# Graph layers: reordered ends of the first and second layer, with the last columns of one score row made on the chip

## What was changed

At the end of the first layer, GpSimd makes `xw + b0 * root` and PE adds it to the sums by a matmul with the identity, so that ScalarE evacuates with a Relu and VectorE has one pass less over each group. The order of VectorE, ScalarE, PE and the DMA queue over the four groups is written out anew: the feature copies stand behind the scalings, ten matmuls without a use stand ahead of the first transposes, the self scores use two banks instead of four, and the features four instead of two. The two exponentials stand ahead of the last copies. The last 1024 columns of the first head's row (`s_row[0]`) come from a matmul with a weight repeated over 128 columns and from two ScalarE copies, and no longer from memory, where three loads remain. At the end of the second layer the first eight slots are converted by ScalarE, slots 0 to 3 ahead of the layer norm, and PE uses slots 0 to 6 between the transposes and products of the groups. Buffers move accordingly.

```diff
-        work = big[:, 0:T * F].rearrange("p (t f) -> p t f", f=F)
-        x1_b = work
+        work = big[:, N + T * F:2 * N].rearrange("p (t f) -> p t f", f=F)
+        x1_b = big[:, T * F:2 * T * F].rearrange("p (t f) -> p t f", f=F)
         x1_tr = big[:, 2 * N:2 * N + TP * P]
-        s_rows = big[0:2 * H, 2 * N + TP * P:2 * N + 2 * TP * P].rearrange("p (b c) -> p b c", c=4 * P)
+        s_rows = [part[0:2 * H, 4 * P * m:4 * P * (m + 1)] for part in (low_part[7], big[:, 2 * N + 3 * N // 4:3 * N]) for m in range(2)]
...
+        w_head0 = early[:, 2 * F + 2 * FN + 2 * H:2 * F + 2 * FN + 2 * H + 2 * P].rearrange("p (e m) -> p e m", e=2)
...
-        scratch = big[:, T * F:2 * T * F].rearrange("p (t f) -> p t f", f=F)
+        scratch = big[:, 5 * T * F:6 * T * F].rearrange("p (t f) -> p t f", f=F)
...
+        EARLY = 8
         def on_act(n):
-            return n % 16 in (1, 3, 5, 7, 9, 11, 13)
+            return n < EARLY or n % 16 in (1, 3, 5, 7, 9, 11, 13)
...
-            elif n < SLOTS:
-                eng.wait_ge(x2_ready, GROUPS)
+            elif n == 3:
+                eng.wait_ge(row_free[0], 2 * PAIRS)
+            elif n == 4:
+                eng.wait_ge(centred, 2 * GROUPS)
...
-            return 16 * pr + (64 if e == 0 else 16)
+            return 16 * pr + (48 if e == 0 else 16)
...
-            store_x1(0)
             store_s(0)
-            sp.wait_ge(srow_stored, 32)
-            sp.wait_ge(x1_ready, 2)
+            store_s(1)
+            sp.wait_ge(srow_stored, 64)
             load_s(0)
-            store_x1(1)
-            store_s(1)
-            store_x1(2)
+            load_s(1)
             store_s(2)
             sp.wait_ge(srow_stored, 96)
             load_s(2)
-            sp.wait_ge(x1_ready, 4)
             store_s(3)
-            load_s(1)
+            for b in range(GROUPS):
+                store_x1(b)
...
-                chain.do(nc.gpsimd.tensor_tensor(xw[:, t, :], xw[:, t, :], d, ALU.mult))
-                chain.do(nc.gpsimd.tensor_tensor(xw[:, t, :], xw[:, t, :], b0_b[:, :].unsqueeze(1), ALU.add))
-            pool.sem_inc(zb_ready, 1)
+                r = root[:, t].unsqueeze(2).to_broadcast([P, 1, F])
+                chain.do(nc.gpsimd.tensor_tensor(z_res[:, 0:1, :], b0_b[:, :].unsqueeze(1), r, ALU.mult))
+                nc.gpsimd.tensor_tensor(xw[:, t, :], xw[:, t, :], z_res[:, 0:1, :], ALU.add).then_inc(loop_ready, 1)
...
-                    nc.scalar.activation(work[:, t, :], bank[b][:, t % 8 * F:(t % 8 + 1) * F], ACT.Copy, scale=dinv[:, t:t + 1])\
+                    nc.scalar.activation(work[:, t, :], bank[b][:, t % 8 * F:(t % 8 + 1) * F], ACT.Relu, scale=dinv[:, t:t + 1])\
...
+            def store_rows(b):
+                act.wait_ge(srow_done, b + 1)
+                nc.scalar.activation(s_rows[b], bank[b % 2][0:2 * H, :], ACT.Copy).then_inc(srow_copied, 1)
+            def evacuated_square(b):
+                square(work, xw, b + 1, b)
+            def normed(b):
+                norm_root(b + 1, 8 * b, 8 * b + 8)
+            def transposed(b):
+                copy_transposed(x1_tr, b, GROUPS + b + 1)
+            act.wait_ge(bank_summed, 2)
+            evacuate(1)
+            evacuated_square(0)
+            act.wait_ge(bank_summed, 3)
+            evacuate(2)
+            evacuated_square(1)
+            normed(0)
+            act.wait_ge(rows_free, T + 4)
+            evacuate(3)
+            evacuated_square(2)
+            transposed(0)
+            normed(1)
+            evacuated_square(3)
+            normed(2)
+            transposed(1)
+            normed(3)
+            store_rows(0)
+            store_rows(1)
+            transposed(2)
+            transposed(3)
+            store_rows(2)
             for m in range(2):
                 act.wait_ge(exp_in, m + 1)
                 f = fac[:, :, :, :].rearrange("p (a m) t h -> p m a (t h)", m=2)[:, 1 - m, :, :]
                 nc.scalar.activation(f, f, ACT.Exp).then_inc(exp_out, 1)
+            last = s_row[0][:, (T - 8) * P:T * P].rearrange("p (k a c) -> p a k c", a=2, c=P)
+            for e in range(2):
+                act.wait_ge(last_cols_done, e + 1)
+                nc.scalar.activation(last[:, e, :, :], bank[4 + e][:, :].rearrange("p (k c) -> p k c", c=P), ACT.Copy).then_inc(last_cols_made, 1)
+            store_rows(3)
...
+                        if k == 3:
+                            act.wait_ge(srow_stored, 2 * 16 * GROUPS)
+                            act.sem_inc(act_passed, 1)
...
+            def centred_square(b):
+                square(feat, scratch, GROUPS + b + 1, b)
+            def normed_again(b):
+                norm_root(GROUPS + b + 1, 8 * b, 8 * b + 8)
+            for n in range(4):
+                convert(n)
+            centred_square(0)
+            normed_again(0)
+            centred_square(1)
+            copy_xt(0)
+            copy_hi(0)
+            normed_again(1)
+            centred_square(2)
+            copy_xt(1)
+            normed_again(2)
+            copy_hi(1)
+            centred_square(3)
+            convert(4)
+            normed_again(3)
+            copy_xt(2)
+            convert(5)
+            copy_hi(2)
+            copy_xt(3)
+            convert(6)
+            copy_hi(3)
+            convert(7)
...
+            def add_loop(j):
+                pe.wait_ge(loop_ready, j + 1)
+                return nc.tensor.matmul(bank[j // 8][:, (j % 8) * F:(j % 8 + 1) * F], ident[:, :], xw[:, j, :],
+                                        start=False, stop=(j == T - 1), skip_group_check=True)
             for j in range(T):
                 pe.wait_ge(z_ready, j + 1)
+                if j >= 1:
+                    add_loop(j - 1)
                 for it in range(T):
                     for q in range(3):
                         last = nc.tensor.matmul(bank[it // 8][:, (it % 8) * F:(it % 8 + 1) * F],
@@ -693,28 +750,67 @@
                                                 start=(j == 0 and it % 8 == 0 and q == 0), stop=(j == T - 1), skip_group_check=True)
                     if j == T - 1 and it % 8 == 7 and it < T - 1:
                         last.then_inc(bank_summed, 1)
+                if j == T - 1:
+                    last = add_loop(j)
...
             def self_rows(b):
-                nc.tensor.matmul(bank[b][0:2 * H, :], ws_d[:, :, :].rearrange("p e h -> p (e h)"), x1_tr[:, 4 * b * P:4 * (b + 1) * P],
+                if b >= 2:
+                    pe.wait_ge(srow_copied, b - 1)
+                nc.tensor.matmul(bank[b % 2][0:2 * H, :], ws_d[:, :, :].rearrange("p e h -> p (e h)"), x1_tr[:, 4 * b * P:4 * (b + 1) * P],
                                  start=True, stop=True).then_inc(srow_done, 1)
...
+            def keep_busy(n):
+                for _ in range(n):
+                    nc.tensor.matmul(bank[5][:, :], adj8[:, 0, 0:P].bitcast(FP8), adj8[:, 0, 0:512].bitcast(FP8), start=True, stop=True)
+            def features(b):
                 for k in range(4):
-                    if b >= 1 and k % 2 == 0:
-                        pe.wait_ge(feat_copied, 2 * b - 1 + k // 2)
-                    last = nc.tensor.matmul(bank[6 + k // 2][:, k % 2 * 2 * FN:(k % 2 + 1) * 2 * FN], x1_tr[:, (4 * b + k) * P:(4 * b + k + 1) * P],
+                    if b >= 2 and k % 2 == 0:
+                        pe.wait_ge(feat_copied, 2 * b - 3 + k // 2)
+                    last = nc.tensor.matmul(bank[FEAT_BANKS[b % 2][k // 2]][:, k % 2 * 2 * FN:(k % 2 + 1) * 2 * FN],
+                                            x1_tr[:, (4 * b + k) * P:(4 * b + k + 1) * P],
                                             w1_d[:, :, :].rearrange("p e n -> p (e n)"), start=True, stop=True)
                     if k % 2 == 1:
                         last.then_inc(feat_done, 1)
+            def last_columns():
+                for e in range(2):
+                    nc.tensor.matmul(bank[4 + e][:, :], w_head0[:, e, :], x1_tr[:, 4 * (GROUPS - 1) * P:4 * GROUPS * P],
+                                     start=True, stop=True).then_inc(last_cols_done, 1)
+            def x1_transposed(b):
+                pe.wait_ge(x1_ready, b + 1)
+                if b >= 2:
+                    pe.wait_ge(tr_copied, GROUPS + b - 1)
+                transpose_group(x1, bank[4 + b % 2], b).then_inc(tr_done, 1)
+            def features_of(b):
+                pe.wait_ge(tr_copied, GROUPS + b + 1)
+                features(b)
+            pe.wait_ge(w1_ready, 1)
+            keep_busy(10)
+            x1_transposed(0)
+            features_of(0)
+            pe.wait_ge(l0_evacuated, T - 8)
+            self_rows(0)
+            x1_transposed(1)
+            features_of(1)
+            self_rows(1)
+            x1_transposed(2)
+            x1_transposed(3)
+            features_of(2)
+            features_of(3)
+            self_rows(2)
+            last_columns()
+            self_rows(3)
+            pe.wait_ge(last_cols_made, 2)
...
+            pe.wait_ge(folds_ready, 1)
```

(129 more changed lines are left out.)

7 lines of the change are left out of this document (removed).

## The program it belongs to

```python
def _layernorm(x, axis=-1, eps=1e-05):
    m = jnp.mean(x, axis=axis, keepdims=True)
    v = jnp.var(x, axis=axis, keepdims=True)
    return (x - m) / jnp.sqrt(v + eps)

# layer 0
deg = adj.sum(axis=0) + 1.0
dinv = jnp.where(deg > 0, jax.lax.rsqrt(deg), 0.0)
z = dinv[:, None] * (x @ W)
out = jax.nn.relu(dinv[:, None] * (adj.T @ z + z) + b)
# layer 1: 8 heads of 8 features
feats = (X @ W).reshape(-1, H, D)
a_self = jnp.einsum('nhd,hd->nh', feats, att_self)
a_neigh = jnp.einsum('nhd,hd->nh', feats, att_neigh)
scores = jax.nn.leaky_relu(a_self.T[:, :, None] + a_neigh.T[:, None, :], negative_slope=0.2)
attn = jax.nn.softmax(scores + (-1e10 * (1.0 - A))[None], axis=-1)
out = jax.nn.relu(jnp.einsum('hij,jhd->ihd', attn, feats).reshape(-1, H * D) + bias)
# layer 2: K = 4 Chebyshev terms
terms = [x, L @ x]
for _ in range(2, K):
    terms.append(2.0 * (L @ terms[-1]) - terms[-2])
out = jnp.einsum('kni,kio->no', jnp.stack(terms), weight)
# layer 3
out = 1.0 - 0.1 * x - 0.01 * jnp.sum(x * (A @ x), axis=1, keepdims=True)
# between all layers
x = _layernorm(x + out)
```

## The kernel as it stood

| | |
|---|---|
| median of 3 runs | 1131.54 us (1129.65 to 1132.31) |
| profiled execution | 1134.77 us |
| its span | 1133.0 us |
| busy PE, VectorE, ScalarE, GpSimd | 832.5, 948.4, 902.4, 88.5 us |
| mean granted TensorE clock | 0.872 |

### Profiler output for the unedited kernel

The page is one execution under the profiler, slowest core; times in us unless marked ns, Lnnn a source line. Parts: engine busy times, 40 slices in busy tenths (PEclk is TensorE's granted clock), DMA queues, the critical chain, the costliest instruction groups (busy, mean ns, idle before and its releaser), DMA issues.

```text
span 1133.0 us, 37566 instructions
## 1 busy us (share of the span) xinstructions
PE 832.5 (73%) x16888; PEld 759.6 (67%) x16888; DVE 948.4 (84%) x1055; ACT 902.4 (80%) x510; POOL 88.5 (8%) x270
## 2 busy tenths in 40 slices
PE   4666675466676666675777665767569999999996
PEld 4666664266676666675767665767548888887885
DVE  3564546689999999999999999999877777679898
ACT  3434343499999999999999997999649787977885
POOL 1444441000000000000000004010000000000000
PEclk8988987678889788888887887889859999999999
DMA  9999990410200202002010020010000000000001
GB/s 334 416 416 416 416 410 31 126 58 3 77 3 3 78 3 76 3 3 77 3 42 38 2 78 3 3 45 3 2 1 1 1 1 1 1 1 1 1 6 33
DMA packets 21885, 90.97 MB, mean 80 GB/s; under 512 B 11232, under 2 KB 11488, under 8 KB 12512
## 3 DMA queue, kind: packets, MB, share of 16 engines
q1 hardware_dynamic: 20832, 88.35, 19.9%
q10 hardware_dynamic: 896, 0.20, 0.1%
HBM read 86.31 MB, written 2.23 MB: 78 GB/s over the span
## 4 chain that ended last, share of the span: by engine, by line
DVE 35%; PE 25%; DMA 14%; issue 13%; ACT 12%; SPq 1%; DVEq 1%; ACTq 0%; POOL 0%; POOLq 0%
PE bank L768 18%; DMA big<-in_adj_dram 13%; DVE big L971 11%; DVE big L962 10%; ACT big L581 7%; ACT low L581 4%; DVE adj L823 2%; DVE ring L1066 2%; PE bank L731 2%; PE bank L782 2%; DVE low L962 1%; DVE low L941 1%; PE bank L779 1%; DVE low L950 1%; PE bank L713 1%
## 5 line engine op out<-in xcount | busy, mean ns | idle before, releaser
L581 ACT ACTIVATE big<-big,low 128x4096 fp8e4<-128x4096 f32 x108 | 394.6, 3696 | 13.1 <-PE bank L731 8.1
L731 PE MATMUL bank<-low,big 128*128 128x54 bf16 x6656 | 242.6, 197 | 149.2 <-DVE big L962 148.3
L731 PEld LDWEIGHTS bank<-low,big 128*128 128x128 fp8e4 x6656 | 223.6, 104 | 157.1 <-issue 157.0
L962 DVE TENSOR_TENSOR big<-big,adj 128x1024 int32<-128x1024 int32 x208 | 254.2, 1247 | 8.1 <-ACT big L581 5.8
L768 PE MATMUL bank<-ring,rhs 128*128 128x512 f32 x1024 | 245.2, 395 | 3.4 <-DVE ring L1066 2.4
L604 ACT ACTIVATE ring<-adj 128x2048 fp32r<-128x2048 fp8e4 x112 | 209.0, 1910 | 33.1 <-PE bank L768 33.1
L971 DVE TENSOR_SCALAR big<-big,low 128x4096 uint8<-128x4096 f32 x100 | 234.7, 2347 | 0.7 <-DVE low L988 0.7
L768 PEld LDWEIGHTS bank<-ring,rhs 128*128 128x128 f32 x1024 | 189.4, 188 | 46.4 <-DVE ring L1066 6.5
L1066 DVE CAST ring<-adj 128x2048 fp32r<-128x2048 fp8e4 x144 | 173.9, 1223 | 40.0 <-PE bank L768 39.2
L581 ACT ACTIVATE low<-big,low 128x4096 fp8e4<-128x4096 f32 x48 | 177.3, 3694 | 0.0
L739 PE MATMUL bank<-low,adj 128*128 128x54 bf16 x4096 | 174.3, 199 | 0.0
(11 more groups left out here) (132 smaller groups left out, 517.4 us busy)
## 6 DMA issues: line engine op xcount, KB each, us to landing
big<-in_adj_dram SPq DMA_DIRECT2D x64, 1024.0 KB, 12.7
big<-scratch_rows SPq DMA_DIRECT2D x7, 2048.0 KB, 8.5
big<-scratch_rows SPq DMA_DIRECT2D x4, 512.0 KB, 4.5
feat<-in_x_dram SPq DMA_DIRECT2D x2, 512.0 KB, 5.8
scratch_x<-big SPq DMA_DIRECT2D x4, 256.0 KB, 3.4
big<-scratch_x SPq DMA_DIRECT2D x1, 1024.0 KB, 5.3
out_dram<-feat SPq DMA_DIRECT2D x8, 128.0 KB, 2.0
scratch_rows<-big SPq DMA_DIRECT2D x8, 16.0 KB
```

What stands on the lines that cost most here:

```text
L581: nc.scalar.activation(mask[k % RING].bitcast(FP8), s_row[e], ACT.Sigmoid, bias=k_cur[:, k:k + 1], scale=STEP, saturate=False).then_inc(cm ...
L731: last = nc.tensor.matmul(bank[SUM_BANKS[e][it // PER_BANK]][:, c0:c0 + C3], m8[:, it * P:(it + 1) * P], g[:, jt, e, :, :].rearrange("p q ...
L962: v.tensor_tensor(m32, m32, a32, ALU.bitwise_and).then_inc(mask_ready, 1)
```

## A guess before measuring

At the first end PE was to set the order, at the second PE was the limit once adjacency rows start. 1131.5 - 5.6 - 4 = 1121.9; predicted 1121.5 us, 1114.5 to 1128.5 in 8 of 10 cases.

## On the chip

Run time stayed within half a per cent, down by 0.25%.

The changed kernel takes 1129.32 us (median of 19 runs, 1126.87 to 1133.08) against 1132.71 us for the kernel before on the same chips (19 runs, 1128.39 to 1134.39). The ratio is 0.9975, interval 0.9964 to 0.9986: about 3 us faster, where the sum of the forecast had 9.6 us. The profiled execution took 1128.42 us, its span is 1126.6 us. That is 6.4 us less than the span of the profiled execution before, so the two traces lie further apart than the medians do.

What follows compares the result with a forecast made beforehand.

Steps and rivals of the forecast that it cites:

- The failing step: Second layer's end: conversions in ScalarE's idle time and seven slots moved in front were to gain 4 us net.
- four conversions are free: Second layer's end: ScalarE idles 14.46 us, so four conversions cost nothing there, and VectorE loses three.
- seven slots: Second layer's end: 1.91 us for a slot, so seven moved in front are 13.4 us of PE work.
- delay the last transposes and products: Second layer's end: the slots in front delay these by some 9 us, as little PE time was free between groups.
- the prediction's strongest way to the other side: Both ends: PE stays slow, front slots take twice as long, gains cancel, loop phases change: about 1135 us; slower 0.08.
- The first layer's end was to gain 5.6 us: First compare near 218.5 instead of 224.1; 9 us less if PE is quick throughout, 1 if it stays slow.
- PE at its quicker level: First layer's end: denser order brings eight feature matmuls from 2.50 to 1.35 us about halfway.
- The round trip of the score rows: First layer's end: 10.0 us from last copy to first compare, not removed, with VectorE's preparation about as long beside it.
- The compares in between are unchanged: Pair loop between the two ends: no change, so nothing in the sum.

## Afterwards

### Why the prediction was wrong

The forecast was 1121.5 us, from gains of 5.6 and 4 us (that sum gives 1121.9); the change brought 3.4 us by the medians (1132.71 to 1129.32, ratio 0.9975, interval 0.9964 to 0.9986). The direction was right. Two terms of the sum were wrong in opposite ways, and a third was put at nothing.

**The failing step: the second layer's end was to gain 4 us, and it costs about 4 us.** With the new second end alone the kernel took 1136.49 us, ratio 1.0036 (1.0023 to 1.005); with the new first end alone 1125.0 us, ratio 0.9944 (0.993 to 0.9959). This is the main cause of the small result. The step reasoned that ScalarE idles 14.46 us there, so that four conversions are free, that seven slots (blocks of adjacency rows in the ring) moved to the front are 13.4 us of work, and that they delay the last transposes and products by some 9 us. Four conversions were free indeed, and VectorE gave up its three there, though it took on those of slots 8 and 10. The work was only half as much, and the conversions of the other slots that ScalarE took over were put at nothing.

- A slot is four matmuls, not eight. 17.45 us for 73 matmuls is 0.96 us a slot, so seven slots are 6.7 us of work, and only that could be won. Against 9 us of delay, the prediction's own sum would then have been a loss of 2.3 us.
- The idle time lay ahead of the groups' chain. Slots 0 to 3 fit into it (four conversions, 7.31 us, and 5.80 us of idle time are left). Those of slots 5 to 7 did not: they stand in ScalarE's program between the copies that the chain of transposes and products waits for, and the last one behind them. In the changed kernel ScalarE's conversion of slot 6 ran from 835.74 for 1.90 us, PE waited 2.48 us for it, the last product came behind that, VectorE stood 5.85 us for ScalarE's copy of that product, and slot 7 waited another 2.48 us for its conversion. Behind each wait PE's granted clock was at the lower of its two levels (0.50, 1.2 of 2.4 GHz), so that slot 6 took 2.07 us and the last product 1.66 us. With slots 6 and 7 converted by VectorE in the time that it idled, and nothing else but slots 8 and 10 put back for them, these took 1.17 and 1.09 us, the kernel took 1123.34 us, ratio 0.9921 (0.9908 to 0.9935), and the stretch from the last matmul of the pairs to slot 15, from which all kernels run alike, fell from 48.7 to 41.4 us; it was 43.9 us before the change. 0.8 us of this fall was there ahead of anything that the two kernels do differently. So the two conversions are enough to explain the whole loss of 4.8 us, and the new end without them was 2.5 us shorter than the old one in these traces.
- The last product was delayed about as much as the prediction said, but by something else. It ended 29.9 us after the pairs before the change and 37.3 us with it, 7.3 us later. In the kernel before it starts at 843.04, 27.9 us after the pairs:

```profile
843.04 2.07 PE L797 MATMUL bank<-low,x_tr 128*128 128x128 f32 x8 [0.69 <-ACT x_tr L595]
```

With PE's old order put back into the whole change, so that no slot stands between the groups, the last product still ended 33.0 us after the pairs, the stretch stayed at 47.4 us and the time at 1128.45 us, ratio 0.9959 (0.9943 to 0.9975). So the rewritten order of VectorE and ScalarE, with ScalarE's first five slots still early, delays the last product by 3 us on its own: VectorE waits 2.1 to 2.9 us for ScalarE's copy of each product, ahead of the next scaling. With the slots between the groups, but slots 6 and 7 converted by VectorE, the last product ended after 32.3 us. The prediction's own reason, slots that delay the transposes, therefore isn't the cause. The slots did meet PE at its slower level, as the prediction's strongest way to the other side had it (slots 0 and 1 took 2.07 and 2.06 us, slots 4 and 5 1.20 us). In the kernel with PE's old order, though, the granted clock was 0.50 until 841 us and the last product took 2.07 us, and with the slots in between it was 1.00 from 830 us on.

**The first layer's end was to gain 5.6 us and gains about 10.** The mechanism, features and score rows that end earlier with PE at its quicker level, was right, and the size was off. The first compare starts at 211.01 us, not near 218.5. PE does reach its quicker level, as was said, but earlier: eight feature matmuls took 2.46 to 2.50 us in the first three groups before, and 1.35 us or less from the second group on now. From 188 to 211 us the granted clock was 0.50 before; from 196 to 209 us it is 1.00 now. The granted clock of the whole stretch is in the tables by window, here the kernel before from the first evacuation to the first AND (length, busy us of PE, of its weight load, of VectorE, ScalarE and GpSimd with instruction counts, then the clock, the DMA share and GB/s), then the changed kernel:

```profile
181.00:228.00 47.00, 21.72 (x150) 13.19 (x146) 30.99 (x64) 20.87 (x48) 0.84 (x2) 0.64 0.29 93
```

```profile
181.00:215.00 34.00, 21.51 (x168) 13.13 (x164) 27.89 (x60) 21.94 (x50) 0.76 (x2) 0.82 0.28 88
```

PE's busy time is 0.2 us less with more work in it, at a clock of 0.82 instead of 0.64 of the full 2.4 GHz, and the stretch is 13 us shorter. VectorE's preparation for the pairs, which stands behind the features, begins 12.0 us earlier (203.42 against 215.45) and takes 11.5 us instead of 12.5 us, 2.77 of which had been a wait for the first compare; the first AND, where the loop of the pairs begins, follows it directly. The round trip of the score rows had been taken as a fixed 10.0 us: from the end of the third copy (204.38) to the first compare (211.01) it is 6.6 us now, as no load waits for the fourth copy. It is no longer what the first AND waits for in this execution. No run separates the new order, the ten matmuls without a use ahead of the transposes and the columns made on the chip from one another, so which of them brings the quicker clock and how much each is worth stays open. The first AND moves from run to run: 224.6 to 228.0 us in three traces with the old end, 214.3 to 218.3 us in five with the new one, so the gain is 10.3 us by the means and 13.1 us in the two traces of before and after.

**"The compares in between are unchanged" held for their code and not for their time.** The loop of the pairs takes 3 us longer, because the change put 78 matmul instructions ahead of it and its head now lies elsewhere in PE's program. With 34 tiny matmuls added at the kernel's start, which bring the head back to its old place as counted from one instruction load to the next, the loop took 584.6 us instead of 587.5; with 94 of them in the kernel before it took 587.6 instead of 584.4, and the kernel 1134.96 us, ratio 1.0027 (1.0011 to 1.0042). The traces show it as idle time of PE without a releaser, 15.9 us against 0.3, with 1.6 to 2.4 us behind each jump back. Part of it comes back in the tail, so that 2.1 us are lost at the pairs' end. The Trainium skill, Runtime: NRT & Kernel Launch, section "Instruction fetch mechanics", says that PE's instructions come in blocks of 256, fetched in sequence, and that a taken branch can stop the engine for the fetch of its target. The trace agrees with loads of 16.4 KB and with the standstills after the jump; that the standstills come 17 matmuls behind the head and not at the head itself, and that they go when the head moves by 67 instructions (from 6629 to 6696 of PE's instructions ahead of it in the traces, against 6441 before the change), is what these runs add.

By the means of the stages: -10.3 us at the first end, +2.1 us in the loop with its tail, +4.7 us to slot 15 (49.0 against 44.3), in sum -3.5 us, near the measured difference of the medians (-3.4 us). That the two meet within 0.1 us is chance, since the first AND alone moves by up to 4 us among traces with the same end. Against the sum of the forecast, 9.6 us, the first end gave 4.7 us more, the second end 8.7 us less, and the loop 2.1 us less.

### What to carry to other kernels

Idle time of an engine is free only at the place in its program order where it lies: work that is put between two copies on which a chain hangs delays the chain, however idle the engine was earlier, so look for the engine that idles at that very moment. Count the matmuls of one unit of work in the source before multiplying a rate from the trace by a number of units. And when code grows ahead of an engine's loop, compare that engine's idle time without a releaser inside the loop: it can change though not a line of the loop did.

### What the runs showed of the hardware

The place of a loop's head in PE's program is worth 3 us in four turns of about 147 us: 584.4 to 584.8 us in three kernels, 587.3 to 588.0 us in five. Beside the standstill of about 2 us behind the jump, there are others further on in the loop with the new place, mostly of 0.2 to 1.1 us (with PE's old order in the second end also one of 1.6 us), and hardly any with the old one; why these come too stays open.

In all three kernels in which PE waited 2.48 us ahead of slot 6 and again ahead of slot 7, its granted clock was 0.50 behind each wait, though it had been 1.00 before; in the kernel without these waits it stayed at 1.00 from 830 to 846 us. A wait of PE costs more than its own length there: slot 6 took 2.07 instead of 1.17 us.
